# A complex mask stored in planes instead of pairs, in a four-layer spectral kernel

## What was changed

The host lays the mask out in planes: in each row of 384 elements first all real parts, then all imaginary parts. Both layouts have rows of 3,072 bytes. ScalarE reads `raw` in that order and writes the squares of one element next to each other, that is, every second word of `squares`, so that GpSimd's addition reads what it read before. TensorE and VectorE read a plane of `raw` as consecutive words, where they read every second word before. The scaling of the group means becomes an operation with two tensor operands, the second a zero column broadcast over the groups.

```diff
+def planes(mask):
+
+    v = mask.view(np.float32).reshape(N, C, S, S, 2)
+    return np.ascontiguousarray(np.moveaxis(v, 4, 3)).reshape(N, C, S, 2 * S)
...
-        raw = sb("raw", P, RAW, SCH, 2 * S)
-        squares = sb("squares", P, SCH, 2 * S)
+        raw = sb("raw", P, RAW, SCH, 2, S)
+        squares = sb("squares", P, SCH, S, 2)
...
-                eng.activation(squares[:, :, :], raw[:, j % RAW, :, :], ACT.Square).then_inc(squares_ready, 1)
+                eng.activation(squares[:, :, :, :].rearrange("p m t r -> p m r t"), raw[:, j % RAW, :, :, :],
+                               ACT.Square).then_inc(squares_ready, 1)
...
-                v = squares[:, :, :].rearrange("p m (t r) -> p m t r", r=2)
-                eng.tensor_tensor(qsum[:, j % 2, :, :], v[:, :, :, 0], v[:, :, :, 1], ALU.add).then_inc(qsum_ready, 1)
+                eng.tensor_tensor(qsum[:, j % 2, :, :], squares[:, :, :, 0], squares[:, :, :, 1], ALU.add).then_inc(qsum_ready, 1)
...
-                v = raw[:, j % RAW, :, :].rearrange("p m (t r) -> p m t r", r=2)
+                v = raw[:, j % RAW, :, ri, :]
                 for k in range(SCH):
                     for m, n in ((0, P), (1, REST)):
                         a = at + k * stride + m * P
-                        last = turn(bank[:, a:a + n], v[0:n, m, k * P:(k + 1) * P, ri])
+                        last = turn(bank[:, a:a + n], v[0:n, m, k * P:(k + 1) * P])
...
-                v = raw[:, j % RAW, :, :].rearrange("p m (t r) -> p m t r", r=2)
-                eng.scalar_tensor_tensor(En[:, j % 2, 0, :, :], v[:, :, 0:HALF, 0], TINY, WN, ALU.add, ALU.mult)
-                eng.tensor_tensor(En[:, j % 2, 1, :, :], v[:, :, 0:HALF, 1], WN, ALU.mult).then_inc(En_ready, 1)
+                v = raw[:, j % RAW, :, :, 0:HALF]
+                eng.scalar_tensor_tensor(En[:, j % 2, 0, :, :], v[:, :, 0, :], TINY, WN, ALU.add, ALU.mult)
+                eng.tensor_tensor(En[:, j % 2, 1, :, :], v[:, :, 1, :], WN, ALU.mult).then_inc(En_ready, 1)
...
-                eng.tensor_scalar(gmean[:, :], gsum[:, at, :], 1.0 / GE, None, ALU.mult).then_inc(gmean_ready, 1)
+                eng.scalar_tensor_tensor(gmean[:, :], gsum[:, at, :], 1.0 / GE, nought[:, 0:1].to_broadcast([P, G]), ALU.mult, ALU.add).then_inc(gmean_ready, 1)
```

More of the change, by code:

```diff
@@ L170, in smear_layers @@
         idft = sb("idft", P, 2, 2, HALF)
+        nought = sb("nought", P, 1)
         tiny2 = sb("tiny2", P, 1)
@@ L345, in load @@
             def load(l, n, j):
-                eng.dma_start(raw[:, j % RAW, :, :],
+                eng.dma_start(raw[:, j % RAW, :, :, :].rearrange("p m r t -> p m (r t)"),
                               masks[l][j, n].rearrange("(m p) f -> p m f", p=P)).then_inc(raw_loaded[j % RAW], 16)
@@ L960, in _ @@
             eng.memset(ones, 1.0)
+            eng.memset(nought[:, :], 0.0)
             eng.memset(keep[:, :], 0.0)
@@ L1319 @@
             if k == "knowledge_mask":
-                a = a.view(np.float32)
+                a = planes(a)
             par[k].append(give(f"L{l}_{k}", a))
```

## The program it belongs to

```python
def isoftmax(x, axis):
    soft = jax.nn.softmax(jnp.abs(x), axis=axis)
    return (soft * jnp.exp(1j * jnp.angle(x))).astype(x.dtype)
sig = jnp.fft.fft(x, n=S, axis=-1)                 # x is group-normalised first (32 groups)
mask = isoftmax(knowledge_mask, axis=-2)
sm = jnp.einsum('bics,jcst->bijct', sig, mask)
tm = jnp.einsum('bjct,jcst->bjcs', sig, mask)
smearA = jnp.fft.irfft((sig[:, None] * sm)[..., :half], n=S, axis=-1)
smearB = jnp.fft.irfft((sig[:, :, None] * tm[:, None])[..., :half], n=S, axis=-1)
entangled = jnp.cos(pol) * smearA + jnp.sin(pol) * smearB
y = jnp.sum(mix * entangled + (1.0 - mix) * x[:, :, None], axis=2) / N
x = x + y
```

## The kernel as it stood

| what | before |
|---|---|
| median of 3 runs | 2538.35 us (2534.46 to 2538.41) |
| profiled execution, its own time | 2522.91 us |
| its span | 2521.1 us, 7.16 us for each of 352 tiles |
| TensorE, matmuls / weight loads, busy | 2344.1 us / 2212.8 us |
| ScalarE, VectorE, GpSimd, busy | 2258.7 us, 2119.0 us, 2106.5 us |
| granted TensorE clock, mean | 0.987 of full speed |
| DMA | 525.87 MB, 209 GB/s on average |

### Profiler output for the unedited kernel

One profiled execution on the slowest core, in us unless ns is written; L12 is line 12 of the kernel. 1 busy time (PEld: TensorE's weight loads), 2 busy tenths in 40 slices (PEclk: granted clock), 3 DMA queues, 4 the chain that ended last, 5 costly groups with the idle time before them and its releaser, 6 DMA issues.

```text
span 2521.1 us, 67542 instructions
## 1 busy us (share of the span) xinstructions
PE 2344.1 (93%) x24762; PEld 2212.8 (88%) x24762; DVE 2119.0 (84%) x5567; ACT 2258.7 (90%) x3440; POOL 2106.5 (84%) x1920
## 2 busy tenths in 40 slices
PE   3999999999899999999989999999998999999997
PEld 2898998989889989999988899989988989899896
DVE  5788888888788888888878888888887888888886
ACT  5899999999799999999969999999997999999993
POOL 3789899888588898889858889898985888889984
PEclk9999999999899999999989999999999999999999
DMA  6577676676467667767647667676774667667672
GB/s 219 169 226 215 214 233 217 212 233 208 160 196 227 219 212 231 224 206 234 214 147 219 214 219 218 222 223 207 230 218 151 213 218 228 213 216 228 213 221 53
DMA packets 286161, 525.87 MB, mean 209 GB/s; under 512 B 16777, under 2 KB 150281, under 8 KB 285705
## 3 DMA queue, kind: packets, MB, share of 16 engines
q1 hardware_dynamic: 285832, 521.55, 66.0%
HBM read 486.41 MB, written 35.07 MB: 207 GB/s over the span
## 4 chain that ended last, share of the span: by engine, by line
PE 58%; ACT 17%; DVE 9%; issue 9%; DMA 4%; POOL 2%; SPq 1%; DVEq 0%; ACTq 0%; POOLq 0%
PE IS L729 18%; PE WR L687 11%; PE QT L687 8%; PE IS L687 6%; PE WR L753 6%; ACT squares L418 5%; ACT wT L424 5%; ACT expT L435 4%; DVE expT L1008 4%; PE IS L849 3%; PE IS L878 2%; ACT wT L429 2%; DMA z_rows<-zrow 2%; DMA zspread<-z_rows 2%; PE IS L859 2%
## 5 line engine op out<-in xcount | busy, mean ns | idle before, releaser
L546 POOL TENSOR_TENSOR qsum<-squares 128x1152 f32<-128x1152 f32 x352 | 742.8, 2110 | 99.5 <-ACT squares L418 99.3
L418 ACT ACTIVATE squares<-raw 128x2304 f32<-128x2304 f32 x352 | 743.0, 2111 | 12.1 <-POOL qsum L546 12.1
L552 POOL TENSOR_TENSOR wT<-wT,expT 128x768 f32<-128x768 f32 x352 | 645.4, 1834 | 106.0 <-ACT expT L435 104.9
L435 ACT ACTIVATE expT<-expT,negk 128x384 f32<-128x384 f32 x1056 | 638.8, 609 | 44.7 <-DVE negk L1013 42.3
L1008 DVE CUSTOM_DVE_ANT_0 expT<-QT,wT 128x384 f32<-128x384 f32 x1056 | 529.5, 551 | 106.5 <-ACT wT L429 81.7
L424 ACT ACTIVATE wT<-QT,tiny 128x1152 f32<-128x1152 f32 x352 | 428.5, 1217 | 61.0 <-PE QT L687 58.5
L729 PE MATMUL IS<-En,sig_even 128*128 128x193 f32 x2304 | 424.7, 334 | 27.7 <-DVE prod L1057 26.9
L687 PE MATMUL QT<-cst,qsum 128*128 128x128 f32 x3168 | 412.0, 276 | 23.7 <-POOL qsum L546 17.0
L729 PEld LDWEIGHTS IS<-En,sig_even 128*128 128x128 f32 x2304 | 372.3, 190 | 55.4 <-issue 54.3
L429 ACT ACTIVATE wT<-wT 128x1152 f32<-128x1152 f32 x352 | 410.9, 1167 | 11.1
L687 PEld LDWEIGHTS QT<-cst,qsum 128*128 128x128 f32 x3168 | 361.0, 143 | 30.0 <-issue 17.6
(11 more groups left out here) (161 smaller groups left out, 3151.7 us busy)
## 6 DMA issues: line engine op xcount, KB each, us to landing
raw<-L_knowledge_mask SPq DMA_DIRECT2D x352, 1152.0 KB, 7.2
zspread<-z_rows SPq DMA_DIRECT2D x344, 193.0 KB, 3.4
z_rows<-zrow SPq DMA_DIRECT2D x344, 96.5 KB, 3.1
dft<-dft_table SPq DMA_DIRECT2D x1, 1152.0 KB, 16.4
xall<-x SPq DMA_DIRECT2D x1, 576.0 KB
out<-xall SPq DMA_DIRECT2D x1, 576.0 KB, 4.9
cst<-consts_table SPq DMA_DIRECT2D x1, 516.0 KB
xall<-x SPq DMA_DIRECT2D x1, 480.0 KB
```

Of the source, the lines that this page charges most:

```text
L418: eng.activation(squares[:, :, :], raw[:, j % RAW, :, :], ACT.Square).then_inc(squares_ready, 1)
L435: e = eng.activation(a, a, ACT.Exp, bias=negk[:, j % 4, k:k + 1], accum_out=zsum[:, j % 4, k:k + 1])
L546: eng.tensor_tensor(qsum[:, j % 2, :, :], v[:, :, :, 0], v[:, :, :, 1], ALU.add).then_inc(qsum_ready, 1)
L552: eng.tensor_tensor(w[:, 0:2, :], w[:, 0:2, :], e[:, 0:2, :], ALU.mult)
```

## Timing with the edit

About level: a run takes 0.27% more time than it did.

The changed kernel takes 2538.72 us (median of 20 runs, 2530.38 to 2544.49), the kernel before 2531.33 us (20 runs, 2526.59 to 2538.53). The ratio is 1.0027, with a 95% interval of 1.0019 to 1.0036: slower by 7 us. The profiled execution has a span of 2535.8 us. The profiled execution of the kernel before (2522.91 us) was quicker than each of its 20 timed runs, so two profiles set side by side show a larger loss (14.7 us of span) than the medians do.

A forecast was written before the change was run, and what follows sets the result against it. All four compute engines were over 80% busy and waiting for one another, TensorE busiest with over half the chain of waits. The sum was 2,538 - 48 - 10 = 2,480 us, range 2,440 to 2,525 us.

The forecast's parts named there:

- The transposes of the mask cost 29 ns each for reading every second word: TensorE: mask transposes take 145 ns each, those of the weights 116 ns; the 29 ns is the price of every second word.
- This is 123 us of TensorE's busy time: TensorE: planes remove 4,224 x 29 ns = 123 us of busy time, leaving about 2,220 us.
- Half of it, 60 us, reaches the end: Line 687's two transpose groups: 429 us of 856 us on the chain, so about 60 us gained; ScalarE takes back some 12 us.
- ScalarE's store to every second word costs nothing: ScalarE's squares: at about one word per ns, 2,111 ns per tile, the store was slow enough to expect no change.
- the 48 us: The forecast's gain from the planes on TensorE, subtracted from 2,538 us.
- half rate or nothing: ScalarE's store: no change expected; at half rate, some 2 us more on each of 352 tiles, ending near 3,200 us.
- The scaling of the means falls to 0.2 us with two operands, worth 10 us: VectorE: 773 ns, 40 times, falls to some 0.2 us, removing about 23 us, of which some 10 us reach the end.
- The rest of the sum: VectorE's other reads of the mask, the DMA's bytes and GpSimd's addition should stay as they are.

## Afterwards

### Why the prediction was wrong

The forecast was a gain of 58 us to 2,480 us; the kernel became 7 us slower. The main cause is that ScalarE's store of the squares to every second word costs more than the planes give. Put alone into the kernel before, the store lengthened each square from 2,111 to 2,385 ns and the kernel by 0.83% (0.57 to 1.08), about 21 us. The planes without that store gained 0.44% (0.24 to 0.63), about 11 us. The two make +0.39%, beside +0.27% (0.19 to 0.36) measured for the whole change, within their intervals. Of the 65 us between forecast and result some 37 us are gain of the planes that did not arrive (48 us less 11 us), 21 us are the store and 10 us the scaling of the group means; these 68 us agree with the 65 us within the intervals.

- *The transposes of the mask cost 29 ns each for reading every second word.* Right: 4,224 of them fell from 611.7 us to 485.1 us, and now take per piece what the transposes of the weights take.
- *This is 123 us of TensorE's busy time.* Too large: the engine's busy time fell by 74.5 us. The groups' times overlap; they add up to 2,664 us before, where the engine was busy for 2344.1 us. A saving that is summed over groups can be more than the engine's.
- *Half of it, 60 us, reaches the end, because half of these groups' time was on the chain of waits, and ScalarE takes back 12 us.* This term was mis-sized: with the planes alone the gain was 11 us. Of 69 us less work on TensorE, in one profile of each, 58 us became TensorE's own waits, half of them for VectorE to finish the product `Et` before the transposes of the weights may write the same PSUM tensor (32.6 us of idle time grew to 62.3 us). The chain told what ended last with the old lengths. Of the eight steps of a channel before, ScalarE was busy 98.5% of the time or more in three; the planes changed these by at most 0.07 us each. What sets every other step is not shown.
- *ScalarE's store to every second word costs nothing.* This step failed. Without the store the planes gain, with it the kernel loses; but had the planes given the 48 us, the store's 21 us would not have turned the sign, so the two misses decided it together. No row showed such a store, and the danger was priced as half rate or nothing; 12% was enough. The square took 2,369 ns in the changed kernel where it took 2,111 ns, 91 us in all, and ScalarE's busy time grew by 65.1 us; its instructions overlap as well. Before, the first square of the program, with TensorE and GpSimd idle beside it, took 2.12 us; changed, it took 2.29 us, so at least 0.17 us of the 0.26 us are there without those two. The Trainium skill, page "SBUF — State Buffer", section "Door 1: The DMA port swizzle", says of SBUF that accesses to the same 16-byte line run at full bandwidth, so that a step of up to four 32-bit words is free; this case's trace doesn't agree for ScalarE's store at a step of two words (2,385 ns where the store in order took 2,111 ns).
- *The scaling of the means falls to 0.2 us with two operands, worth 10 us.* Wrong twice; no row was named for the 0.2 us. It took 1,018 ns, and with the old form put back in the changed kernel 1,015 ns; each of the 40 ended 0.03 to 0.06 us after an instruction of GpSimd, in both forms. It takes 0.19 us where GpSimd is between two instructions: that happened once, in the kernel whose squares read the planes in turn. And here it was worth nothing: without the operation the changed kernel took 1.0034 times the time before, and the step after it was 0.31 us longer where its own was 0.37 us shorter. The Trainium skill, page "SBUF — State Buffer", section "Who interferes with whom", says that a VectorE instruction with two SBUF inputs contends with a GpSimd instruction that reads SBUF, and that a scaling by a constant can take the same pair of ports in its fast mode; the trace agrees, with 40 of 40 scalings that end with GpSimd's instruction in either form. A form with one operand outside SBUF was not tried.

The rest of the sum stood: VectorE's product `En` from the planes took 757 ns (758 ns before), GpSimd's addition 2,108 ns (2,110 ns before), and the DMA moved the same 525.87 MB.

What stays open is why a store to every second word is slower on ScalarE, and what makes the rest of the 0.26 us when all engines run.

### What to carry to other kernels

When several engines are over 80% busy and wait for one another, expect only a part of its busy time from relieving one of them (here 11 us of 69 us), and price first what the change adds to the other busy engines. That an engine moves about one word per ns does not make an access to every second word free: look for a row of that engine with that access, and without one leave room for a tenth to a quarter (here 12% for the store to every second word, 26% for the read in jumps). A short operation that takes far longer than its size may be waiting for another engine: see in the timeline whether its end is always another engine's end before changing its form.

### What was not expected of the hardware

- TensorE's transposes from every second word: 145 ns per piece by busy time; from consecutive words 115 ns (485.1 us / 4,224). Their weight loads took 210 ns and 142 ns.
- ScalarE's square of 2,304 words: 2,111 ns in order, 2,369 to 2,385 ns when stored to every second word, 2,652 ns when read in jumps of 384 words, two words to a loop.
- GpSimd's addition of 1,152 pairs: 2,108 ns when both operands are neighbours and each is read at every second word, 2,654 ns when they lie in two planes, each read word by word.
- VectorE's scaling of 32 columns in SBUF: 773 to 2,388 ns on average in these kernels, by what GpSimd was running; it was longest (2,388 ns) where GpSimd's addition of two planes was running in 36 of 40 cases, and took 0.19 us the one time that it started between two instructions of GpSimd.
